# A four-layer graph network: message layers 1 to 3 load the edge weights that layer 0 stores

## What was changed

Layer 0 (`"mlp"`) copies each pair of edge matrices from PSUM to SBUF on ScalarE (`weights_out`), VectorE multiplies from SBUF instead of PSUM, and the matrices are stored to DRAM in halves of 13 columns. Layers 1 to 3 (`"stored"`) load them (3.4 MB per chunk), multiply 13 columns at once on VectorE, add the upper eight inputs to the lower eight (`fold`), and let TensorE add the eight that are left, by matmuls with the identity; VectorE copies the sums from PSUM (`collect`) and scans. These layers gather 14 columns and pick 12. The second convolution gathers 11 and picks 15, in 5 groups. In all stages that pick, the picked rows lie with the blocks innermost ("c f" in place of "f c"), so that the reduction in `keep` reads adjacent elements. The buffers in SBUF are laid out anew.

```diff
+EDGE = ("mlp", "stored")
+CHH = CH // 2
...
-PICK = {"gcn1": (12, 2), "gcn2": (12, 4)}
-PICK.update({f"nnconv{i}": (8, 2) for i in range(DEPTH)})
+PICK = {"gcn1": (12, 2), "gcn2": (15, 5)}
+PICK.update({f"nnconv{i}": (12 if i else 8, 2) for i in range(DEPTH)})
...
+    def load_w(k, s):                                    # DMA queue of SyncE
+        for h in range(2):
+            if not known(k) or k >= 2:
+                sp.wait_ge(in_summed, k * 2 + (2 * NCH * (st - 3) + h - 3))
...
+            sp.dma_start(edge_w[2 * s + h].rearrange("p u c -> p (u c)"), w_v[:, k, h, :]).then_inc(w_loaded[2 * s + h], 16)
...
+                elif kind == "stored":                   # GpSimd, before it gathers half n
+                    pool.wait_ge(weighed, k * 2 + (2 * NCH * (st - 3) + n - 3))
...
+    def weights_out(k, s, i):                            # ScalarE, layer 0
...
+        act.wait_ge(w_ready, k * PAIRS + (i + 1))
+        nc.scalar.activation(w_out_rows[:, 2 * i:2 * i + 2, :].rearrange("p u c -> p (u c)"),
+                             ps[:, W_BANKS[ring(W_RING, s, i)], :], ACT.Copy).then_inc(w_out, 1)
...
+    def sum_inputs(k, s, h):                             # TensorE, layers 1 to 3
+        base = 2 * NCH * (st - 3)
+        pe.wait_ge(folded, k * 2 + (base + h + 1))
...
+        for i in range(8):
+            mm = nc.tensor.matmul(ps[:, W_BANKS[2 * s + h], 0:CHH * 16].rearrange("p (u o) -> p u o", u=CHH), ident[:, :],
+                                  parts[:, :, i, :], start=(i == 0), stop=(i == 7))
+        mm.then_inc(in_summed, 1)
...
-                            kept[(g - 1) % 2][:, 0:per * FAR * CP].rearrange("p (u f c) -> p u c f", u=per, f=FAR),
+                            kept[(g - 1) % 2][:, 0:per * FAR * CP].rearrange("p (u c f) -> p u c f", u=per, f=FAR),
...
                 v.tensor_tensor(prod[i % 3].rearrange("p t (i o) -> p t i o", i=16),      # VectorE, layer 0
-                                ps[:, W_BANKS[ring(W_RING, s, i)], :].rearrange("p (t i o) -> p t i o", t=2, i=16),
+                                w_out_rows[:, 2 * i:2 * i + 2, :].rearrange("p t (i o) -> p t i o", i=16),
...
+    def weigh_w(k, s, h):                                # VectorE, layers 1 to 3
...
+        v.tensor_tensor(w, w, r[:, h * CHH:(h + 1) * CHH, :].unsqueeze(3).broadcast_to([P, CHH, 16, 16]), ALU.mult)\
+            .then_inc(weighed, 1)
+    def fold(k, s, h):
+        w = edge_w[2 * s + h]
+        dve.wait_ge(weighed, k * 2 + (base + h + 1))
+        v.tensor_tensor(w[:, :, 0:P], w[:, :, 0:P], w[:, :, P:2 * P], ALU.add).then_inc(folded, 1)
...
+    def chunk_w(k, s):
+        before = not known(k) or k >= 1
+        weigh_w(k, s, 0)
+        if before:
+            collect(k - 1, 1 - s, 0)
+        fold(k, s, 0)
+        weigh_w(k, s, 1)
+        if before:
+            collect(k - 1, 1 - s, 1)
+        fold(k, s, 1)
+        if before:
+            scan_w(k - 1, 1 - s)
+        if not known(k) or k + 1 < NCH:
+            keep(k + 1, 1 - s)
```

More of the change, by code:

```diff
@@ L43 @@
 CC = 256
-STAGES = [("gcn1", 16, "plain"), ("gcn2", 32, "plain")] + [(f"nnconv{i}", 16, "mlp") for i in range(DEPTH)] \
+STAGES = [("gcn1", 16, "plain"), ("gcn2", 32, "plain")] + [(f"nnconv{i}", 16, "stored" if i else "mlp") for i in range(DEPTH)] \
     + [("rgcn1", 32, "weighted"), ("rgcn2", 16, "weighted")]
@@ L144, in build @@
         rel_index = dram("rel_index", [P, COLS], I32)
+        w_dram = dram("w_dram", [P * COLS, CC])
         rel_hot = dram("rel_hot", [P, NCH * RP * REL], BF16)
@@ L213, in build @@
         scanned_rows = [carve(P, CH, 32) for _ in range(2)]
+        shared = at[0]
         h1s = [carve(KD, 2 * P) for _ in range(H_RING)]
-        shared = at[0]
-        ysb = carve(NP, NT, CC)
         at[0] = shared
[L218 to L225, removed]
+        prod = [carve(P, 2, CC) for _ in range(3)]
         hot = [carve(P, NEAR, MAXPICK * P, dt=BF16) for _ in range(2)]
@@ L231, in build @@
         kept = [carve(P, 480) for _ in range(2)]
+        far_off = [carve(P, MAXPICK * P, dt=BF16) for _ in range(2)]
+        edge_w = [carve(P, CHH, CC) for _ in range(4)]
+        rest_ = at[0]
+        at[0] = rest_ - 4 * CHH * CC
+        h2s = [carve(KD, CH * P) for _ in range(2)]
+        w_out_rows = carve(P, CH, CC)
+        assert at[0] == rest_
+        at[0] = rest_ - 4 * CHH * CC
+        ysb = carve(NP, NT, CC)
+        at[0] = rest_ - 4 * CHH * CC
+        by_rel = [carve(P, RP, REL * 16) for _ in range(2)]
+        by_relT = [carve(REL * 16, RP // 4 * P) for _ in range(2)]
+        rel_hots = carve(P, NCH * RP, REL, dt=BF16)
+        wideT = [carve(32, 3 * P) for _ in range(2)]
+        assert at[0] <= rest_ - 2 * CHH * CC
+        at[0] = rest_ - 2 * CHH * CC
         feat = carve(NP, NT, 48)
         shared = at[0]
-        prod = [carve(P, 2, CC) for _ in range(3)]
         agg = carve(NP, NT, 32)
@@ L237, in build @@
         featT = carve(48, N)
-        far_off = [carve(P, MAXPICK * P, dt=BF16) for _ in range(2)]
-        rest_ = at[0]
+        assert at[0] <= rest_
         at[0] = shared
         eaTs = [carve(K9, CH * P, dt=BF16) for _ in range(2)]
+        assert at[0] <= rest_
         at[0] = rest_
@@ L342, in build @@
         h2_ready = sem("h2_ready"); h2_made = sem("h2_made")
+        w_out = sem("w_out"); w_stored = [sem(f"w_stored{h}") for h in range(2)]
+        w_loaded = [sem(f"w_loaded{q}") for q in range(4)]
+        weighed = sem("weighed"); folded = sem("folded"); in_summed = sem("in_summed"); edge_copied = sem("edge_copied")
         w_ready = sem("w_ready"); prod_done = sem("prod_done"); reduced = sem("reduced")
@@ L409, in pick_groups @@
             per = m // groups
-            return [(g, CH - m + g * per, per, (2 if STAGES[st][2] == "mlp" else 0) + g) for g in range(groups)]
+            return [(g, CH - m + g * per, per, (2 if STAGES[st][2] in EDGE else 0) + g) for g in range(groups)]
         def groups_before(st):
@@ L545, in body @@
                         if not known(k) or k >= 2:
-                            sp.wait_ge(w_ready, k * PAIRS + (NCH * PAIRS * (st - 2) - PAIRS))
-                        elif st > 2:
-                            sp.wait_ge(w_ready, NCH * PAIRS * (st - 2))
+                            sp.wait_ge(w_ready, k * PAIRS - PAIRS)
                         elif k == 0:
@@ L560, in body @@
                         sp.dma_start(h2s[s], h2_v[:, k, :]).then_inc(h2_loaded[s], 16)
+                    if kind == "stored":
+                        load_w(k, s)
                     if not isinstance(k, int) or k >= 2:
                         store(k - 2, s)
+                w_v = w_dram.rearrange("(p k h u) c -> p k h (u c)", p=P, k=NCH, h=2)
+                def load_w(k, s):
+                    for h in range(2):
+                        if not known(k) or k >= 2:
+                            sp.wait_ge(in_summed, k * 2 + (2 * NCH * (st - 3) + h - 3))
+                        elif k == 0:
+                            sp.wait_ge(w_stored[h], 16 * NCH)
+                        elif h == 0:
+                            sp.wait_ge(dense_done, st + 2)
+                        sp.dma_start(edge_w[2 * s + h].rearrange("p u c -> p (u c)"), w_v[:, k, h, :]).then_inc(w_loaded[2 * s + h], 16)
                 if st:
@@ L638, in paced_before @@
             def paced_before(st):
-                return 1 + (NCH - 5) * sum(2 if kind == "mlp" else 1 for _, _, kind in STAGES[:st])
+                return 1 + (NCH - 5) * sum(2 if kind in EDGE else 1 for _, _, kind in STAGES[:st])
             for st, (name, C, kind) in enumerate(STAGES[:upto]):
@@ L652, in body @@
                     first_part = D // 4 * 2
-                    parts = [(0, first_part), (first_part, D)] if kind == "mlp" else [(0, D)]
+                    parts = [(0, first_part), (first_part, D)] if kind == "mlp" else [(0, CHH), (CHH, D)] if kind == "stored" else [(0, D)]
                     for n, (u0, u1) in enumerate(parts):
@@ L656, in body @@
                             if kind == "mlp":
-                                pool.wait_ge(prod_done, k * PAIRS + (NCH * PAIRS * (st - 2) - 2 * PAIRS + u1 // 2))
+                                pool.wait_ge(prod_done, k * PAIRS + (u1 // 2 - 2 * PAIRS))
+                            elif kind == "stored":
+                                pool.wait_ge(weighed, k * 2 + (2 * NCH * (st - 3) + n - 3))
                             else:
@@ L677, in _ @@
                     pool.wait_ge(h1_ready, NCH * PAIRS)
+                if kind == "mlp":
+                    for h in range(2):
+                        pool.wait_ge(w_stored[h], 16 * NCH)
                 for t in range(NT):
@@ L751, in hots @@
                                              bias=neg_lanes[:, near:near + 1]).then_inc(off_made, 1)
+                        yield
                     if near:
@@ L802, in _, with rows_out @@
                 st = 2 + d
-                def chunk(k, s):
```

(116 more changed lines are left out.)

## The program it belongs to

```python
def gcn_conv(x, W, b, src, dst, n):            # twice: 16 -> 48, 48 -> 32 features
    ...
    msg = h[s] * norm[:, None]
    out = jax.ops.segment_sum(msg, d, num_segments=n)
    return out + b
...
w = _kernel_net(edge_attr, kW1, kb1, kW2, kb2, kW3, kb3).reshape(-1, LATENT, LATENT)   # one 16x16 matrix per edge
for i in range(DEPTH):                          # DEPTH = 4
    msg = jnp.einsum('ei,eio->eo', nodes[src], w)
    agg = jax.ops.segment_sum(msg, dst, num_segments=n)
    agg = agg * inv_deg
    nodes = jax.nn.gelu(agg + nodes @ root_W[i] + root_b[i])
```

## Baseline

| quantity | value |
| --- | --- |
| median of 3 runs | 8849.57 us |
| the profiled execution's own time | 8849.51 us |
| its span in the profile | 8847.7 us |
| TensorE matmul busy | 6472.9 us (73%) |
| VectorE busy | 6934.5 us (78%) |
| ScalarE busy | 2118.3 us (24%) |
| GpSimd busy | 6031.0 us (68%) |
| the GELU that ends layer 0, of layer 3 (line 819) | begin at 2486.7 and 4928.0 us: three layers apart, 813.7 us each |
| 800 us inside the message layers (3200 to 4000): VectorE, GpSimd, TensorE, ScalarE busy | 721.6, 566.8, 713.2, 342.2 us |

### Its profile

How to read it: one execution, slowest core, us unless ns; L and a number is a source line. 1 busy time by engine, 2 the same in 40 slices (tenths; PEclk the granted TensorE clock), 3 DMA queues, 4 the chain that set the end, 5 groups by cost and what they waited for, 6 DMA issues and landing times.

```text
span 8847.7 us, 141173 instructions
## 1 busy us (share of the span) xinstructions
PE 6472.9 (73%) x49882; PEld 4409.0 (50%) x49882; DVE 6934.5 (78%) x10342; ACT 2118.3 (24%) x2706; POOL 6031.0 (68%) x5496
## 2 busy tenths in 40 slices
PE   0599677699979979997999578567756666666661
PEld 0366577566656656665666477556732222222220
DVE  5644466499969979996999366355559999999998
ACT  0266000244344425443444100100000010010010
POOL 1477577677667757775776477577777777777771
PEclk9999788799989989998999666677755555555555
DMA  3254222233323323332333122121114344344342
GB/s 125 80 160 150 46 53 55 55 97 105 85 78 96 105 67 95 96 105 67 96 96 94 43 53 51 36 35 30 30 56 155 145 158 155 145 158 155 145 160 102
DMA packets 377963, 844.92 MB, mean 95 GB/s; under 512 B 186171, under 2 KB 293407, under 8 KB 340692
## 3 DMA queue, kind: packets, MB, share of 16 engines
q1 hardware_dynamic: 199569, 722.95, 22.6%
q0 software_dynamic: 173776, 67.08, 6.7%
q10 hardware_dynamic: 4464, 52.82, 1.4%
HBM read 386.02 MB, written 456.18 MB: 95 GB/s over the span
## 4 chain that ended last, share of the span: by engine, by line
issue 36%; DVE 32%; POOL 24%; DMA 4%; PE 2%; DVEq 1%; SPq 0%; ACT 0%; POOLq 0%
POOL arena L666 21%; DVE arena L1508 7%; DVE arena L1666 4%; DVE arena L1695 4%; DVE arena L1501 3%; POOL arena L679 3%; DVE arena L1710 2%; DVE arena L1686 2%; DVE arena L1543 1%; DVE arena L1409 1%; DVE arena L1416 1%; DMA arena<-dst_rows,arena 1%; DVE arena L1655 1%; DMA arena<-table,index 1%; PE ps L988 1%
## 5 line engine op out<-in xcount | busy, mean ns | idle before, releaser
L666 POOL DMA_INDIRECT arena<-table,index x3100 | 3039.3, 980 | 1220.5 <-issue 871.8
L949 PE MATMUL ps<-arena 128*128 128x80 bf16 (+1 forms) x35805 | 2033.8, 220 | 373.1 <-DVE arena L1409 148.5
L949 PEld LDWEIGHTS ps<-arena 128*128 128x128 bf16 x35805 | 1934.1, 105 | 575.0 <-issue 245.2
L1134 PE MATMUL ps<-arena 17*128 17x512 f32 x1612 | 1398.4, 1061 | 792.4 <-DVE arena L1655 744.3
L988 PE MATMUL ps<-kW3s,arena 128*128 128x256 f32 x6448 | 1835.0, 407 | 0.0
L698 POOL DMA_INDIRECT arena<-table,index x806 | 1571.6, 1950 | 288.5 <-issue 245.4
L1508 DVE TENSOR_REDUCE arena<-arena 128x32 f32<-128x512 f32 x1612 | 1610.3, 1005 | 0.0
L1134 PEld LDWEIGHTS ps<-arena 17*128 17x128 f32 x1612 | 523.2, 329 | 1666.2 <-DVE arena L1655 966.6
L666 POOL DMA_INDIRECT arena<-rel,index x961 | 1027.6, 1069 | 448.4 <-issue 278.4
L988 PEld LDWEIGHTS ps<-kW3s,arena 128*128 128x128 f32 x6448 | 1098.6, 190 | 452.9 <-issue 367.6
L1501 DVE TENSOR_TENSOR arena<-ps,arena 128x512 f32<-128x512 f32 x1612 | 1078.6, 676 | 40.5 <-DMA arena<-table,index 36.3
(11 more groups left out here) (289 smaller groups left out, 5415.0 us busy)
## 6 DMA issues: line engine op xcount, KB each, us to landing
arena<-h_dram SPq DMA_DIRECT2D x124, 1664.0 KB
sum_rows<-arena SPq DMA_DIRECT2D x62, 3328.0 KB, 10.1
peak_rows<-arena SPq DMA_DIRECT2D x62, 1664.0 KB, 16.7
arena<-table,index POOLq DMA_INDIRECT x3906, 3.4
h_dram<-arena ACTq DMA_DIRECT2D x31, 1664.0 KB
sums<-arena SPq DMA_DIRECT2D x186, 208.0 KB
arena<-pick_index SPq DMA_DIRECT2D x93, 384.0 KB
arena<-pick_index SPq DMA_DIRECT2D x124, 256.0 KB
```

The lines of the kernel that those rows point to most:

```text
L666: nc.gpsimd.indirect_dma_start(r[:, u * C:(u + 1) * C], None, tables[st], bass.IndirectOffsetOnAxis(index[:, s, u:u + 1], 0))\
L949: mm = nc.tensor.matmul(to, hot[s][:, near, c * P:(c + 1) * P], part[:, near, :], start=(near == 0 and q == 0), stop=(near == NEAR - 1 and ...
L1134: nc.tensor.matmul(ps[:, u % RING, :], efTs[s][:, u * P:(u + 1) * P], Wcat.rearrange("p a b -> p (a b)"), start=True, stop=True).then_inc( ...
```

## On the chip

Change in run time: +0.4%.

The changed kernel takes 8884.93 us (8881.54 to 8896.88, 6 runs) against 8852.6 us of the kernel before in the same sessions: a ratio of 1.004, 95% interval 1.0027 to 1.0053. It is slower by 32 us; about 170 us were forecast.

What follows compares the result with a forecast made beforehand. VectorE and GpSimd were taken as both nearly full, with held-up gathers making layers 1 to 3 take 25.3 us per chunk. Sum: 8850 + 165 + 30 + 55 - 80, about 9020 us, range 8640 to 9300.

Steps and rivals of the forecast that it cites:

- a time this close to the old one: Whole kernel: the outcome "same", given chance 0.04, beside faster 0.29 and slower 0.67.
- The main cause: Layers 1 to 3: products reading both operands from SBUF hold up gathers; GpSimd loses some 6.5 us a chunk, up to 11.
- the size of layers 1 to 3: Layers 1 to 3: 1.8 us x 93 chunks, about 165 us more, plus 30 us for first masks and last hops.
- The hold-up itself: Layers 1 to 3, per chunk: four operations of 3.6 + 1.8 + 3.6 + 1.8 us let about four gathers through; 25.3 us expected.
- The ends: Layers 1 to 3: longer first masks on ScalarE and further hops in the last chunk, 10 us a layer, 30 in all.
- Layer 0: Layer 0: multiply reads SBUF too, 18 gathers each delayed 0.1 us, 2 us a chunk, 50 to 60 us more.
- The second convolution: Second convolution: pace moves from 14 gathers to 225 matmuls of 0.08 us, 18 instead of 19.5 us; 50 to 90 us less.
- The strongest way to end faster: Layers 1 to 3: gathers slip past products, chunk takes 21 us, saving 2.5 us x 93, about 8620 us; faster had chance 0.29.

## Review

### Why the prediction was wrong

The forecast was 9020 us; the kernel took 8884.93 us against 8852.6 before. The direction and the main cause were right, the size was not: about 170 us more were forecast, 32 came, and a time this close to the old one had been given a chance of 0.04.

**The main cause.** The change takes work off VectorE and TensorE, but its new products read both operands from SBUF, and such an operation holds up a GpSimd gather issued meanwhile. GpSimd was nearly full already (18 gathers, about 22.6 us a chunk), so it became the pace of all four message layers. In 600 us of layers 1 to 3 the mean gather went from 0.957 to 1.439 us, and 14 gathers took longer than 18 had. Giving the product of these layers one operand in PSUM and the folding to TensorE, with the same size and count of products, brought the gather to 0.961 us and the whole to 8592.76 us; leaving out nearly all weight loads left the gather at 1.466 us and the whole at 8868.74 us. The stored weights cost the kernel 218 us: without them, with only the two other parts of the change, it took 8666.78 us.

The Trainium skill has this in "SBUF — State Buffer", section "Who interferes with whom": a VectorE instruction with two SBUF inputs contends with a GpSimd instruction that reads SBUF, and one with at most one such input, outside the two-port modes, does not. The traces agree, if a gather, which takes its row numbers from SBUF (`index`), is such a GpSimd instruction: 4.26 us for a gather issued inside a product with two SBUF operands, 0.94 us inside one with a PSUM operand. Of the two-port modes no run here tells.

**The step that failed: the size of layers 1 to 3.** The forecast was 1.8 us more for each of 93 chunks, plus 10 us at the ends of each layer, about 195 us; they cost 99.5 us. In layer 1 before, VectorE's products ran for 733.3 us, 31 chunks of 23.66, after a lead of 40.6 us and ahead of 40.9 us. Afterwards GpSimd's gathers ran for 771.8 us, 31 chunks of 24.90 on average, after a lead of 17.8 us and ahead of 57.4 us. Two things were off:

- The rise was charged to all 31 chunks of a layer. The hold-up itself was priced well: the chunk was put at 25.3 us, that is 17.9 us for 14 gathers and 7.4 us of hold-ups, and the four held gathers of a typical chunk (4.26, 1.77, 3.23 and 1.78 us) cost 7.3 us. From the third chunk of a layer on the mean was 25.2 us, in part by luck: three chunks of about 30 us in each layer, in which GpSimd paused, are in it, and the others took 24.7. But the first chunk's gathers run before the layer has any product and took 17.5 us, the second's 23.5 to 24.3, and the old chunk took 23.66, not 23.5 us. So the mean rise in layer 1 is 1.24 instead of 1.8 us, 52 us less over 93 chunks.
- The ends were counted as extra work. But the pace moved to the engine that starts each layer: GpSimd's run begins with its first gather at 17.8 us, where VectorE's had to wait until 18 gathers had landed, at 40.6 us. The end did grow, by 16.5 us, for two products with their foldings and sums and two scans follow the last gather. Lead and end together fell from 81.5 to 75.2 us, instead of rising by 10: 16 us less in each of three layers.

**Layer 0.** 55 us were forecast, 70 measured: gathers of 1.095 instead of 0.963 us, as foreseen (0.1 us each), and a small operation of GpSimd's own between them (line 691), not foreseen, 0.62 instead of 0.21 us. With the product from PSUM again, layer 0 took 841.8 us instead of 908.5. With the stored weights left out and only the two other parts of the change in place it took 823.9, so that some 18 us of what layer 0 pays stay unexplained.

**The second convolution.** 80 us less were forecast, 115 measured. That TensorE would take over the pace from the gathers was right. Its matmul was taken at the old 0.080 us, at a granted clock of 0.86, a mean of stretches at 1.2 and at 2.4 GHz; without gaps it ran at 1.00, 2.4 GHz throughout, and took 0.069 us, so that 225 of them take 15.5 instead of 18 us a chunk. Picking 12 columns again brought the stage back to 711.4 us.

**The order of the picked rows** was counted as nothing. The reduction over adjacent elements takes 0.64 instead of 0.96 us, and the first relational layer, where GpSimd seemed to be the limit, fell from 771.4 to 754.0 us; with the old order put back alone it took 771.4 us.

Together: the forecast of 170 us more, less 95.5 (layers 1 to 3), 35 (second convolution) and 23 (the other stages), plus 15 (layer 0), gives about 32 us. The strongest way to end faster, gathers slipping past the products for about 8620 us, did not come about; with one operand of the product in PSUM and no folding on VectorE it did, at 8592.76 us.

### What to carry to other kernels

Before moving an operand from PSUM to SBUF, look at what GpSimd issues meanwhile: a VectorE operation with two SBUF operands stops its gathers, and keeping one operand in PSUM (here a copy of 0.37 us for a product of 3.62 us) takes the stall away; with all hold-ups out and a load issued earlier the kernel took 8349.26 us, 5.6% under the one before. When a change moves the pace to another engine, price the first chunks and the ends of the loop for the new one. And when a change closes TensorE's gaps, price its matmuls at the clock of a stretch that has none.

### What the runs showed of the hardware that was not expected

- In the second convolution TensorE with gaps (77% busy) had a granted clock of 0.86, changing between 1.2 and 2.4 GHz, and without gaps one of 1.00, and a matmul fell from 0.080 to 0.069 us.
- With 3.4 MB of loads a chunk, GpSimd paused for 6 to 7 us once in eight chunks between two gathers, without any wait that the profile shows; with the loads nearly left out the long chunks were gone (25.2 instead of 28.9 us at most). What it waits for there is not settled.
- Reducing over adjacent elements took 0.64 us for 480 elements, over strided ones 0.96 us.
